# A recurrent scan in two halves: beta of one half by broadcast DMA, v products ahead, one outer product moved in front of the other half's beta spread

## The chip, the cores and the metric

The kernel runs on one core of a Trainium2 chip. The metric is the device time of one execution in microseconds; the time before is 7654.54 us, the median of 3 runs (7653.83 to 7661.63).

## The reference

The kernel computes four layers on 32 sequences of 512 steps with 256 features: a recurrent attention layer, a routed feed-forward layer, a small attention layer over the features, and the feed-forward layer again. The change is in the first, whose core is (8 heads, 32 x 32 state for each):

```python
xp = silu(x @ W_in.T)
k, v, q = proj(W_k), proj(W_v), proj(W_q)          # of xp, [batch, t, head, 32]
beta = sigmoid(proj(W_beta) + b_beta)
def step(S, inp):                                  # 512 steps, one behind the other
    k, v, q, beta = inp
    kn = k / (norm(k) + 1e-6)
    retrieved = einsum('bhij,bhj->bhi', S, kn)
    delta = v - retrieved
    S = tanh(beta[..., None] * S + delta[..., None] * kn[..., None, :])
    Sq = einsum('bhij,bhj->bhi', S, q)
    return S, Sq * silu(Sq)
```

## The kernel before

The program is a chain of phases with a barrier between them. `project_phase` makes k, q, v and beta and stores them in device memory; `scan_phase` walks the 512 steps; the other phases (not touched) follow.

**The projection** goes over 32 tiles of four sequences by 128 steps. v and beta land together in a tile `vb` (float32); three bfloat16 parts of it whose sum is the value are made by two casts on ScalarE (lines 720 and 724) and two subtractions on VectorE (lines 630 and 634), and stored from one buffer `parts` (line 503) as `v_rows` and `b_rows`. `first_part` waits until the last tile's parts are stored. TensorE goes through k, v and beta of two sequences, the input product of the next tile, q, the other two sequences, the transposes of k and those of the tile after next.

**The scan** splits the 32 sequences in two halves u = 0 and 1, whose state is a tile of 128 x 1024 float32 each, in SBUF, in two copies that take turns. A step of one half is:

- `spread_beta` (line 216): two TensorE products spread beta's parts over `acc[:, u]` in PSUM, once the squash of the step before has read `acc`;
- `scale` (line 297): VectorE multiplies `acc` by the state, in place;
- `retrieve` (lines 223 and 226): four products spread v into `ret`, four with the negated k (`kz`) on the state take the retrieved value off;
- `delta` (line 299): VectorE masks `ret` into `dm`;
- `outer` (line 244): four products of `kr` (k laid out by rows, zeros elsewhere) and `dm` are added to `acc`;
- `squash` (line 312): ScalarE writes tanh of `acc` as the new state;
- `readout` (line 234) and its copy to `qo` (line 316) of the new state.

Each engine runs its instructions in the order of the code; semaphores join the engines. TensorE's order, written out by hand, interleaves the halves: spread 1, outer 0, retrieve 1, readout 1, spread 0 (of the next step), outer 1, retrieve 0, readout 0. VectorE's is scale 0, delta 0, scale 1, delta 1. GpSimd makes `kz`, `qz` and `kr` for a block of 8 steps one block ahead (`expand`, 16 instructions, lines 192, 194 and 198). SyncE's queue issues all DMAs: at the end of a block the rows of the block after next, in every fourth block a chunk of k, q and k's rows, and the stores of the block. A loop body holds 64 steps.

Of the kernel before, what the change touches and what calls it, by code (L numbers as in the profile page):

```python
# [49 lines left out]
def scan_phase(nc, kT, qT, kN, vR, bR, cell, T):  # L50
# [4 lines left out]
    with ExitStack() as ctx:  # L55
# [6 lines left out]
        krow = sb("krow", [P, 2, TC, 2, 32])  # L62
# [3 lines left out]
        rows = sb("rows", [P, 2, TS, 2, 512], BF16)  # L66
# [6 lines left out]
        row4 = sb("row4", [P, 2, 4, 2, 8])  # L73
        rowaq = sb("rowaq", [P, 2, 4])
# [6 lines left out]
        consts_made, masks_done, rows_cleared = map(sem, ("s_cmade", "s_masks", "s_rclear"))  # L81
        state_ready = [sem(f"s_state{u}") for u in (0, 1)]
        beta_ready = [sem(f"s_beta{u}") for u in (0, 1)]
# [7 lines left out]
        rows_loaded = [sem(f"s_rows{e}") for e in (0, 1)]  # L91
        stored = [sem(f"s_stored{e}") for e in (0, 1)]
        expanded, passed = map(sem, ("s_exp", "s_pass"))
        AHEAD = 16
        EX = 16
        CONSTS = 21
        LOADS = 6 * 16
        ROWLOADS, STORES = 5 * 16, 8 * 16
# [5 lines left out]
        def _(sp):  # L104
            def load_chunk(c, r):
                now, part, at = bass.ds(c * TC, TC), bass.ds(c // (P // TC), 1), bass.ds(c % (P // TC) * TC, TC)
                sp.dma_start(kbuf[:, r], kT[part, :, :, at].rearrange("o p g t -> p (o g) t")).then_inc(loaded[r], 16)
                sp.dma_start(qbuf[:, r], qT[part, :, :, at].rearrange("o p g t -> p (o g) t")).then_inc(loaded[r], 16)
                for z in range(4):
                    sp.dma_start(krow[32 * z:32 * z + 32, r], kN[now].rearrange("t (u z) (r j) -> r t u z j", u=2, j=32)[:, :, :, z]  # L110
                                 ).then_inc(loaded[r], 16)

            def load_rows(m, e):
                now = bass.ds(m * TS, TS)
                sp.dma_start(rows[12:60, e, :, :, 0:256], vR[now].rearrange("t u z k c -> (z k) (t u) c")).then_inc(rows_loaded[e], 16)
                for w in (0, 1):
                    for h in (0, 1):
                        sp.dma_start(rows[64 * w:64 * w + 12, e, :, :, 256 * h:256 * h + 256].rearrange("k t u c -> k (t u) c"),
                                     bR[now, :, 2 * w + h].rearrange("t u k c -> k (t u) c")).then_inc(rows_loaded[e], 16)
# [18 lines left out]
            load_chunk(0, 0)  # L138
            sp.wait_ge(rows_cleared, 2)
            load_rows(0, 0)  # L140
            load_rows(1, 1)
            load_chunk(1, 1)
            with sp.Fori(0, NS // 8 - 1) as n:
                for k in range(8):
                    after(n * 8 + k, k % 2, True, (n * 2 + 2 + k // 4, k // 4) if k % 4 == 2 else None)
            for m in range(NS - 8, NS):
                after(m, m % 2, m + 2 < NS, None)
# [9 lines left out]
        def _(pool):  # L157
# [5 lines left out]
            nc.gpsimd.memset(row4[:].rearrange("p a q w c -> p (a q w c)"), 0.0).then_inc(consts_made, 1)  # L163
# [3 lines left out]
            pool.wait_ge(consts_made, 5)  # L167
            select(headq[:], [[-32, 4]], 0, 1, ALU.is_ge, 0.0)
            for a in (0, 1):
                select(row4[:, a], [[-1, 4], [-64, 2], [-4, 8]], -32 * a, 1, ALU.not_equal, 1.0)  # L170
            select(col4[:], [[-32, 4], [-4, 8]], 0, 1, ALU.is_ge, 0.0)
            pool.wait_ge(consts_made, 9)
            select(headq[:], [[32, 4]], 31, -1, ALU.is_ge, 0.0)
            select(col4[:], [[32, 4], [4, 8]], 3, -1, ALU.is_ge, 0.0)
            for s in range(3):
                pool.wait_ge(consts_made, 11 + 3 * s)
                select(spread_v[:].rearrange("p (z c q) -> p z c q", z=4, c=8), [[-12, 4], [0, 8], [-1, 4]], -12 - 4 * s, 1, ALU.not_equal, 1.0)
                for w in (0, 1):
                    if w:
                        pool.wait_ge(consts_made, 13 + 3 * s)  # L180
# [3 lines left out]
            pool.wait_ge(masks_done, 3)  # L184

            def expand(m, r, k, e):
# [9 lines left out]
                for a in (0, 1):  # L196
# [4 lines left out]
            with pool.Fori(0, NS // 8) as n:  # L201
# [6 lines left out]
        def _(pe):  # L208
# [3 lines left out]
            def spread_beta(u, t, e, k):  # L212

                pe.wait_ge(state_ready[u], t + 1)
                for w in (0, 1):
                    mm = nc.tensor.matmul(acc[:, u, 512 * w:512 * w + 512], spread_b[64 * w:64 * w + 64], rows[64 * w:64 * w + 64, e, k, u],  # L216
                                          start=True, stop=False, skip_group_check=True)
                mm.then_inc(beta_ready[u], 1)

            def retrieve(u, t, par, e, k):  # L220

                for z in range(4):
                    nc.tensor.matmul(ret[32 * z:32 * z + 32, u, 0:256], spread_v[:, 32 * z:32 * z + 32], rows[:, e, k, u, 0:256],
                                     start=True, stop=False, skip_group_check=True)
# [48 lines left out]
            spread_beta(0, 0, 0, 0)  # L273
# [10 lines left out]
        def _(dve):  # L284
            for u in (0, 1):
                nc.vector.memset(state[:, 0, u], 0.0).then_inc(state_ready[u], 1)
            for e in (0, 1):
                nc.vector.memset(rows[:, e], 0.0).then_inc(rows_cleared, 1)
            dve.wait_ge(consts_made, CONSTS)
            nc.vector.tensor_reduce(rowaq[:].rearrange("p a q -> p (a q)"), row4[:].rearrange("p a q w c -> p (a q) (w c)"), AX_X, ALU.add).then_inc(masks_done, 1)  # L290
# [3 lines left out]
            def step(t, par):  # L294
                for u in (0, 1):
                    dve.wait_ge(beta_ready[u], t + 1)
                    nc.vector.tensor_tensor(acc[:, u], acc[:, u], state[:, par, u], ALU.mult).then_inc(scaled_ready[u], 1)  # L297
                    dve.wait_ge(ret_ready[u], t + 1)
                    nc.vector.tensor_tensor(dm[:, u].rearrange("p (c i) -> p c i", i=N), ret[:, u, 0:256].rearrange("p (c i) -> p c i", i=N),  # L299
                                            colm[:].unsqueeze(2).to_broadcast([P, 8, N]), ALU.mult).then_inc(delta_ready[u], 1)  # L300

            with dve.Fori(0, NS // LOOP) as n:
                for s in range(LOOP * TS):
                    step(n * LOOP * TS + s, s % 2)
# [85 lines left out]
def project_phase(nc, x, W_in, W_k, W_v, W_q, W_beta, b_beta, kT, qT, kN, vR, bR, T):  # L390
# [3 lines left out]
    with ExitStack() as ctx:  # L394
# [28 lines left out]
        parts = sb("parts", [P, 3, 2048], BF16)  # L423
# [15 lines left out]
        k_stored, q_stored, kn_stored, vb_stored = map(sem, ("s_kst", "s_qst", "s_knst", "s_vbst"))  # L439
# [28 lines left out]
        def _(sp):  # L468
# [28 lines left out]
            def store_parts(B, tt):  # L497
# [1616 lines left out]
```

## Time and profile before

| what | value |
|---|---|
| median of 3 runs | 7654.54 us |
| profiled execution | 7662.13 us, span 7660.4 us |
| TensorE products busy | 6777.0 us (88%) |
| VectorE busy | 4670.2 us (61%) |
| ScalarE busy | 3835.0 us (50%) |
| GpSimd busy | 2945.7 us (38%) |
| scaling in the scan, line 297 | 1024 times, 1233 ns; idle before it 481.9 us |
| squash, line 312 | 1024 times, 1024 ns; idle before it 1020.1 us |
| expansions on GpSimd, lines 192, 194, 198 | 2562, 2051 and 1582 ns each |

Busy time of an engine is an average over phases with different limits, and a busy TensorE is not one at its peak, since its products overlap. In the scan no engine is busy all the time; what sets the step there is read from the timeline, by following each start to what it waited for. The profiled execution took 7.6 us more than the median of the runs.

### The profile page before, as it was taken

What the parts mean: (1) busy time and instruction counts of PE and PEld (TensorE: products, weight loads), DVE (VectorE), ACT (ScalarE), POOL (GpSimd) and SP (SyncE); (2) the same over time, 40 slices, a digit from 0 to 9 for tenths busy, and PEclk for the clock granted to TensorE, in tenths of its full rate; (3) what the DMA queues carried; (4) which work ended last, traced back from release to release, by engine and by line L of the source; (5) the groups of instructions that cost most, each with busy time, mean ns of one, the idle gap of its engine ahead of it and who ended that gap; (6) DMA issues with size and microseconds to landing.
All of it is one profiled execution on the core that took longest, in us unless ns stands there. A gap on an engine that the chain in (4) does not pass through costs nothing. (4 is left out here: it accounts for less than half of the span.)

```text
span 7660.4 us, 158862 instructions
## 1 busy us (share of the span) xinstructions
PE 6777.0 (88%) x56168; PEld 3698.8 (48%) x56168; DVE 4670.2 (61%) x7496; ACT 3835.0 (50%) x6068; POOL 2945.7 (38%) x2820
## 2 busy tenths in 40 slices
PE   8888699999999999989549978899999999973699
PEld 4444355555555555547336645333333333342466
DVE  6666566666666666658541146677777777765311
ACT  4555355555555555556522134466666666644211
POOL 0000677777777777741114300122222222220243
PEclk9999899999999999999769999899999999986799
DMA  4554443333432334227311146433333333252111
GB/s 134 165 156 155 69 60 44 46 45 41 62 46 40 45 46 55 36 43 217 110 35 58 49 149 207 134 87 84 83 88 82 85 84 83 75 186 83 43 58 44
DMA packets 1238752, 653.47 MB, mean 85 GB/s; under 512 B 650422, under 2 KB 1213116, under 8 KB 1238332
## 3 DMA queue, kind: packets, MB, share of 16 engines
q1 hardware_dynamic: 1219900, 597.26, 32.9%
q0 software_dynamic: 18432, 50.36, 2.1%
q8 instruction: 295, 4.83, 0.3%
q14 instruction: 125, 1.02, 0.1%
HBM read 360.34 MB, written 285.51 MB: 84 GB/s over the span
## 5 line engine op out<-in xcount | busy, mean ns | idle before, releaser
L312 ACT ACTIVATE state<-acc 128x1024 f32<-128x1024 f32 x1024 | 1048.8, 1024 | 1020.1 <-PE acc L244 1020.1
L297 DVE TENSOR_TENSOR acc<-acc,state 128x1024 f32<-128x1024 f32 x1024 | 1262.5, 1233 | 481.9 <-PE acc L216 462.0
L1994 DVE TENSOR_REDUCE atmx<-atqp 128x2 f32<-128x1024 f32 x1024 | 1252.6, 1224 | 404.1 <-PE atqp L1913 350.5
L2048 ACT ACTIVATE atal<-atkp 128x512 f32<-128x512 f32 x2048 | 1114.1, 599 | 681.3 <-PE atkp L1922 679.9
L244 PE MATMUL acc<-dm,kr 64*128 64x256 f32 x8192 | 1131.0, 392 | 17.7 <-issue 15.8
L192 POOL TENSOR_SCALAR kz<-kbuf,negq 128x512 f32<-128x512 f32 x256 | 655.8, 2562 | 638.9 <-PE acc L244 625.2
L244 PEld LDWEIGHTS acc<-dm,kr 64*128 64x128 f32 x8192 | 786.5, 187 | 88.6 <-issue 19.3
L1892 POOL TENSOR_SCALAR_AFFINE_SELECT atlow<-atal 128x512 f32<-128x512 f32 x512 | 324.8, 634 | 1214.1 <-ACT atal L2048 1214.1
L198 POOL TENSOR_SCALAR kr<-krow,rowaq 128x512 f32<-128x512 f32 x512 | 790.9, 1582 | 0.0
L1922 PE MATMUL atkp<-atqk 99*128 99x512 bf16 x2048 | 692.6, 387 | 53.5 <-DMA atqk<-atrow 3.7
L299 DVE TENSOR_TENSOR dm<-ret,colm 128x256 f32<-128x256 f32 x1024 | 435.1, 425 | 424.0 <-PE ret L226 424.0
L1913 PE MATMUL atqp<-atqk 96*128 96x512 bf16 x2048 | 619.6, 384 | 24.4 <-DMA atqk<-qk_dram 20.5
L234 PE MATMUL sq<-state,qz 128*32 128x256 f32 x8208 | 623.9, 381 | 0.5 <-ACT state L312 0.5
L226 PE MATMUL ret<-state,kz 128*32 128x256 f32 x8192 | 622.6, 381 | 0.0
L194 POOL TENSOR_SCALAR qz<-qbuf,headq 128x512 f32<-128x512 f32 x256 | 525.0, 2051 | 0.0
L216 PE MATMUL acc<-rows,spread_b 64*128 64x512 bf16 x2048 | 401.9, 389 | 134.4 <-POOL kr L198 71.6
L316 ACT COPY qo<-sq 128x256 f32<-128x256 f32 x1026 | 382.2, 373 | 177.2 <-PE sq L234 79.1
L216 PEld LDWEIGHTS acc<-rows,spread_b 64*128 64x128 bf16 x2048 | 98.5, 93 | 626.7 <-ACT state L312 510.5
L1934 PE MATMUL atpo<-atal,atone 128*32 128x512 f32 (+3 forms) x4096 | 382.3, 445 | 1.2 <-ACT atal L2048 1.0
L1922 PEld LDWEIGHTS atkp<-atqk 99*128 99x128 bf16 x2048 | 156.4, 96 | 467.6 <-ACT atal L2048 356.8
L234 PEld LDWEIGHTS sq<-state,qz 128*32 128x32 f32 x8208 | 247.1, 110 | 199.6 <-issue 3.6
L561 PE MATMUL p_vb<-w_vb,xp 128*128 128x512 f32 x512 | 268.6, 674 | 73.9 <-ACT vb L748 73.9
(356 smaller groups left out, 9607.9 us busy)
## 6 DMA issues: line engine op xcount, KB each, us to landing
qk_dram<-prparts SPq DMA_DIRECT2D x384, 128.0 KB
atqk<-qk_dram SPq DMA_DIRECT2D x256, 192.0 KB, 3.0
atqk<-qk_dram SPq DMA_DIRECT2D x256, 128.0 KB, 2.8
v_rows_dram<-parts SPq DMA_DIRECT2D x32, 768.0 KB, 4.2
b_rows_dram<-parts SPq DMA_DIRECT2D x32, 768.0 KB, 6.5
rows<-v_rows_dram SPq DMA_DIRECT2D x64, 384.0 KB
rows<-b_rows_dram SPq DMA_DIRECT2D x256, 96.0 KB
xt<-in_L_attn_a_x_dram SPq DMA_DIRECT2D x32, 512.0 KB, 6.2
```

What stands on the lines that cost most here:

```text
L192: nc.gpsimd.tensor_scalar(kz[:, e, :, :, q::4], kbuf[:, r, :, at].rearrange("p (g c) t -> p t g c", c=8), negq[:, q:q + 1], None, ALU.mult ...
L194: nc.gpsimd.tensor_scalar(qz[:, e, :, :, 8 * q:8 * q + 8], qbuf[:, r, :, at].rearrange("p (g c) t -> p t g c", c=8), headq[:, q:q + 1], No ...
L198: nc.gpsimd.tensor_scalar(kr[:, e, :, :, a, 32 * q:32 * q + 32], krow[:, r, at], rowaq[:, a, q:q + 1], None, ALU.mult).then_inc(expanded, 1)
L226: mm = nc.tensor.matmul(ret[32 * z:32 * z + 32, u, 0:256], kz[:, e, k, 4 * u + z], state[:, par, u, 256 * z:256 * z + 256], start=False, s ...
L234: mm = nc.tensor.matmul(sq[32 * z:32 * z + 32, u, 0:256], weights(4 * u + z), state[:, par, u, 256 * z:256 * z + 256], start=True, stop=Tr ...
L244: mm = nc.tensor.matmul(acc[:, u, 256 * z:256 * z + 256], kr[64 * w:64 * w + 64, e, k, u, a], dm[64 * w:64 * w + 64, u], start=False, stop ...
L297: nc.vector.tensor_tensor(acc[:, u], acc[:, u], state[:, par, u], ALU.mult).then_inc(scaled_ready[u], 1)
L312: nc.scalar.activation(state[:, 1 - par, u], acc[:, u], ACT.Tanh).then_inc(state_ready[u], 1)
L1913: mm = nc.tensor.matmul(qp[:, c % 2, s], qk[0:R3, r, 0, h, qb * P:qb * P + P], qk[0:R3, r, 1, h, :], start=True, stop=True)
L1922: nc.tensor.matmul(kp[:, w % 2], qk[0:R3 + 3, r, 1, h, kb * P:kb * P + P], qk[0:R3 + 3, r, 0, h, :], start=True, stop=True).then_inc(k_don ...
L1994: nc.vector.tensor_reduce(mx[:, e, 0, 2 * c:2 * c + 2], qp[:, c % 2], AX_X, ALU.max, negate=True).then_inc(mx_done, 1)
L2048: nc.scalar.activation(al[:, s, h], kp[:, w % 2], ACT.Exp).then_inc(ex_done, 1)
```

## The change

- Beta of half 0 is stored in full float32 by the projection (`b_full`) and read in the scan by DMAs that give each of 32 partitions the same 16 KB (`load_beta`, four for four steps, into one half of `beta0`). `scale` of half 0 multiplies `beta0` by the state, both in SBUF, and writes `acc`; that half has no spread.
- The spread of half 1 stands behind outer 0 on TensorE; the v products (`spread_values`) are taken out of `retrieve` and stand ahead of the outer product or behind the readout; `retrieve` now waits for the state.
- `kr` is cleared once, and its non-zero blocks come by DMA from k's rows, 16 of 128 pieces a block; GpSimd keeps 8 instructions a block. The first block's expansions are VectorE's.
- k and q chunks come in quarters; SyncE waits for the end of a block's outer products before it loads rows.
- The projection has two `parts` buffers; beta's parts are stored for half 1 alone.

The diff, cut to its core:

```diff
         @block.sync
+                for z in range(4):
+                    for q in range(4):
+                        sp.dma_start(kr[32 * z + q:32 * z + 32:4, e, :, :, z % 2, 32 * q:32 * q + 32].rearrange("c t u j -> c (t u) j"),
+                                     kN[now].rearrange("t (u z) (c q j) -> z q c (t u) j", u=2, q=4, j=32)[z, q]).then_inc(rows_loaded[e], 16)
+
+            def load_beta(m, r):
+                now = bass.ds(m * TS + 4 * r, 4)
+                for q in range(4):
+                    sp.dma_start(beta0[32 * q:32 * q + 32, r], bF[now, q].rearrange("t z c -> t (z c)").partition_broadcast(32)
+                                 ).then_inc(beta_loaded[r], 16)
...
-            def after(m, e, rows_ahead, chunk):
-
-                sp.wait_ge(ret_ready[1], m * TS + TS)
+            def block_ahead(m, e, beta_ahead, rows_ahead, chunk):
+
+                if beta_ahead:
+                    sp.wait_ge(scaled_ready[0], m * TS + 4)
+                    load_beta(m + 1, 0)
+                    sp.wait_ge(scaled_ready[0], m * TS + TS)
+                    load_beta(m + 1, 1)
+                sp.wait_ge(outer_ready[1], m * TS + TS + AHEAD)
...
         @block.gpsimd
-                for a in (0, 1):
-                    for q in range(4):
-                        nc.gpsimd.tensor_scalar(kr[:, e, :, :, a, 32 * q:32 * q + 32], krow[:, r, at],
-                                                rowaq[:, a, q:q + 1], None, ALU.mult).then_inc(expanded, 1)
...
         @block.tensor
+            def spread_values(u, e, k):
+
+                for z in range(4):
+                    nc.tensor.matmul(ret[32 * z:32 * z + 32, u, 0:256], spread_v[:, 32 * z:32 * z + 32], rows[u][:, e, k, 0:256],
+                                     start=True, stop=False, skip_group_check=True)
+
+            def retrieve(u, t, par, e, k):
 
                 pe.wait_ge(state_ready[u], t + 1)
...
-                    spread_beta(1, t, e, k)
                     outer(0, t, e, k)
+                    spread_beta(t, e, k)
                     retrieve(1, t, par, e, k)
                     readout(1, t, par, lambda g: qz[:, (s - 1) // TS % 2, (s - 1) % TS, g])
                     if not (last and s == LOOP * TS - 1):
...
-                        spread_beta(0, t + 1, e2, k2)
+                        spread_values(0, e2, k2)
                         outer(1, t, e, k)
                         retrieve(0, t + 1, 1 - par, e2, k2)
                         readout(0, t + 1, 1 - par, lambda g: qz[:, e, k, g])
+                        spread_values(1, e2, k2)
...
         @block.vector
+            def step(m, k, t, par):
+                if k % 4 == 0:
+                    dve.wait_ge(beta_loaded[k // 4], m * BETALOADS + BETALOADS)
+                dve.wait_ge(state_ready[0], t + 1)
+                nc.vector.tensor_tensor(acc[:, 0], beta0[:, k // 4, k % 4], state[:, par, 0], ALU.mult).then_inc(scaled_ready[0], 1)
+                delta(0, t)
+                dve.wait_ge(beta_ready, t + 1)
+                nc.vector.tensor_tensor(acc[:, 1], acc[:, 1], state[:, par, 1], ALU.mult).then_inc(scaled_ready[1], 1)
+                delta(1, t)
...
 def project_phase
-        parts = sb("parts", [P, 3, 2048], BF16)
+        parts = sb("parts", [P, 2, 3, 2048], BF16)
...
-            def first_part(n):
-                wait(act, vb_stored, n * 32)
+            def first_part(n, e, uses):
+                wait(act, vb_stored[e], uses * 32)
```

TensorE's order in the scan's loop before, one step, beginning with spread 1 (`rows,spread_b` is the beta spread, `rows,spread_v` the v products, `dm,kr` the outer product, `state,kz` the retrieval, `state,qz` the readout):

```order
L216 MATMUL acc<-rows,spread_b 128x512 x2
L244 MATMUL acc<-dm,kr 128x256 x4
L223 MATMUL ret<-rows,spread_v 32x256 x4
L226 MATMUL ret<-state,kz 32x256 x4
L234 MATMUL sq<-state,qz 32x256 x4
L214 REGISTER_ALU
L216 MATMUL acc<-rows,spread_b 128x512 x2
L244 MATMUL acc<-dm,kr 128x256 x4
L223 MATMUL ret<-rows,spread_v 32x256 x4
L226 MATMUL ret<-state,kz 32x256 x4
L234 MATMUL sq<-state,qz 32x256 x4
```

And the same step after the change, beginning with outer 0:

```order
L278 MATMUL acc<-dm,kr 128x256 x4
L239 MATMUL acc<-rows_vb,spread_b 128x512 x2
L260 MATMUL ret<-state,kz 32x256 x4
L268 MATMUL sq<-state,qz 32x256 x4
L253 MATMUL ret<-rows_v,spread_v 32x256 x4
L278 MATMUL acc<-dm,kr 128x256 x4
L258 REGISTER_ALU
L260 MATMUL ret<-state,kz 32x256 x4
L268 MATMUL sq<-state,qz 32x256 x4
L253 MATMUL ret<-rows_vb,spread_v 32x256 x4
```

The one beta spread that is left has moved from ahead of outer 0 to behind it, and the v products from behind each outer product to ahead of it.

VectorE's order in the loop before:

```order
L297 TENSOR_TENSOR acc<-acc,state 128x1024
L299 TENSOR_TENSOR dm<-ret,colm 128x256
L297 TENSOR_TENSOR acc<-acc,state 128x1024
L299 TENSOR_TENSOR dm<-ret,colm 128x256
L296 REGISTER_ALU
```

And after:

```order
L349 TENSOR_TENSOR acc<-beta,state 128x1024
L342 TENSOR_TENSOR dm<-ret,colm 128x256
L352 TENSOR_TENSOR acc<-acc,state 128x1024
L342 TENSOR_TENSOR dm<-ret,colm 128x256
L348 REGISTER_ALU
```

The order is the same; the first scaling takes beta from SBUF instead of `acc`.

## Rows read from the trace of the kernel before

**Rows 1.** Squashes of the scan by line: ns shortest/middle/longest, first and last start
```profile
L312 ACT ACTIVATE state<-acc x1024: 1024/1024/1032, 837.8 to 3398.1; 128x1024 f32<-128x1024 f32 x171
```

**Rows 2.** Timeline of the scan, two half steps (start, length, engine, line, operation)
```profile
2500.99 0.39 PE L216 MATMUL acc<-rows,spread_b 64*128 64x512 bf16 x2
...
2501.21 1.10 PE L244 MATMUL acc<-dm,kr 64*128 64x256 f32 x8
2501.42 1.23 DVE L297 TENSOR_TENSOR acc<-acc,state 128x1024 f32<-128x1024 f32 x1 [0.39 <-PE acc L216]
...
2502.24 0.29 PE L223 MATMUL ret<-rows,spread_v 128*32 128x256 bf16 x4
...
2502.34 1.02 ACT L312 ACTIVATE state<-acc 128x1024 f32<-128x1024 f32 x1 [0.94 <-PE acc L244]
2502.36 0.60 PE L226 MATMUL ret<-state,kz 128*32 128x256 f32 x8
...
2502.79 0.61 PE L234 MATMUL sq<-state,qz 128*32 128x256 f32 x8
2503.04 0.42 DVE L299 TENSOR_TENSOR dm<-ret,colm 128x256 f32<-128x256 f32 x1 [0.39 <-PE ret L226]
...
2503.42 0.39 PE L216 MATMUL acc<-rows,spread_b 64*128 64x512 bf16 x2
```

**Rows 3.** Timeline where VectorE came late once
```profile
3085.46 1.23 DVE L297 TENSOR_TENSOR acc<-acc,state 128x1024 f32<-128x1024 f32 x1 [2.75 <-issue]
3086.60 0.41 DVE L299 TENSOR_TENSOR dm<-ret,colm 128x256 f32<-128x256 f32 x1
...
3087.16 1.13 PE L244 MATMUL acc<-dm,kr 64*128 64x256 f32 x8 [1.66 <-DVE dm L299]
...
3088.23 0.29 PE L223 MATMUL ret<-rows,spread_v 128*32 128x256 bf16 x4
```

**Rows 4.** Timeline of one projection tile, TensorE and the cast
```profile
302.05 3.62 PE L553 MATMUL p_k<-w_k,xp 128*128 128x256 f32 x16
...
305.50 3.60 PE L561 MATMUL p_vb<-w_vb,xp 128*128 128x512 f32 x8
...
309.06 1.90 ACT L720 CAST parts<-vb 128x2048 bf16<-128x2048 f32 x1 [4.92 <-DMA b_rows_dram<-parts]
...
312.37 3.60 PE L569 MATMUL p_turned<-xp,w_q 128*128 128x512 f32 x8
...
318.19 5.40 PE L561 MATMUL p_vb<-w_vb,xp 128*128 128x512 f32 x8 [2.23 <-ACT vb L748]
...
323.43 1.04 PE L577 MATMUL p_xp<-p_ident,kn 128*128 128x128 f32 x8
...
325.18 3.62 PE L553 MATMUL p_k<-w_k,xp 128*128 128x256 f32 x16
```

**Rows 5.** Waits of line 720, ScalarE's first cast: releaser, us, times
```profile
  DMA b_rows_dram<-parts: 152.9, 31
```

**Rows 6.** Line 2012 (both inputs in SBUF): length of one, min/median/max
```profile
L2012 DVE TENSOR_TENSOR atxt<-atxt,aton x128: 424/425/780, 4932.2 to 6721.2; 128x256 f32<-128x256 f32 x128
```

**Rows 7.** Timeline of attention, one of its two longest
```profile
6699.11 0.63 POOL L1892 TENSOR_SCALAR_AFFINE_SELECT atlow<-atal 128x512 f32<-128x512 f32 x1 [2.67 <-ACT atal L2048]
6699.24 0.78 DVE L2012 TENSOR_TENSOR atxt<-atxt,aton 128x256 f32<-128x256 f32 x1
```

**Rows 8.** Timeline of the scan's start
```profile
803.10 2.47 POOL L192 TENSOR_SCALAR kz<-kbuf,negq 128x512 f32<-128x512 f32 x1 [13.74 <-DMA krow<-kN_dram]
...
832.94 0.61 PE L216 MATMUL acc<-rows,spread_b 64*128 64x512 bf16 x2 [71.55 <-POOL kr L198]
```

**Rows 9.** SyncE's queue in one block of the scan: DMA issues
```profile
2530.21 5.79 SPq L123 DMA_DIRECT2D cell_dram<-qo  x8
```

**Rows 10.** Windows of the scan and of a weight load (last columns clock, DMA share, GB/s)
```profile
2000.00:2500.00 500.00, 477.89 (x5896) 265.16 (x5896) 325.65 (x393) 273.85 (x393) 366.28 (x195) 0.98 0.36 48
...
3948.00:3950.00 2.00, 0.00 (x0) 0.00 (x0) 0.00 (x0) 0.00 (x0) 1.56 (x2) 0.50 0.94 352
```

More of the change, by code:

```diff
@@ L65, in scan_phase @@
         kr = sb("kr", [P, 2, TS, 2, 2, P])
-        rows = sb("rows", [P, 2, TS, 2, 512], BF16)
+        rows_v = sb("rows_v", [P, 2, TS, 256], BF16)
+        rows_vb = sb("rows_vb", [P, 2, TS, 512], BF16)
+        beta0 = sb("beta0", [P, 2, 4, 1024])
         dm = sb("dm", [P, 2, 256])
@@ L104, in _, with load_chunk @@
         def _(sp):
[L105 to L111, printed above, removed]
+            def load_chunk(c, r, quarters):
+                part, at = bass.ds(c // (P // TC), 1), bass.ds(c % (P // TC) * TC, TC)
+                for j in quarters:
+                    g = slice(16 * j, 16 * j + 16)
+                    sp.dma_start(kbuf[:, r, g], kT[part, :, g, at].rearrange("o p g t -> p (o g) t")).then_inc(loaded[r], 16)
+                    sp.dma_start(qbuf[:, r, g], qT[part, :, g, at].rearrange("o p g t -> p (o g) t")).then_inc(loaded[r], 16)
@@ L195, in expand @@
                                             headq[:, q:q + 1], None, ALU.mult).then_inc(expanded, 1)
-                for a in (0, 1):
-                    for q in range(4):
-                        nc.gpsimd.tensor_scalar(kr[:, e, :, :, a, 32 * q:32 * q + 32], krow[:, r, at],
-                                                rowaq[:, a, q:q + 1], None, ALU.mult).then_inc(expanded, 1)
-            with pool.Fori(0, NS // 8) as n:
+            for k in range(1, 8):
+                if k == 1:
+                    pool.wait_ge(loaded[0], LOADS)
+                if k == 4:
+                    pool.wait_ge(loaded[1], LOADS)
+                expand(k, k // 4, k, k % 2)
+            with pool.Fori(1, NS // 8) as n:
                 for k in range(8):
@@ L291, in _ @@
             nc.vector.tensor_reduce(colm[:], col4[:].rearrange("p z c -> p c z"), AX_X, ALU.add).then_inc(masks_done, 1)
             nc.vector.tensor_scalar(negq[:], headq[:], -1.0, None, ALU.mult).then_inc(masks_done, 1)
[L294 to L300, printed above, removed]
+            dve.wait_ge(masks_done, 2)
@@ new lines, in _ @@
+            dve.wait_ge(loaded[0], LOADS)
+            for q in range(4):
+                nc.vector.tensor_scalar(kz[:, 0, :, :, q::4], kbuf[:, 0, :, 0:TS].rearrange("p (g c) t -> p t g c", c=8),
+                                        negq[:, q:q + 1], None, ALU.mult).then_inc(expanded, 1)
+                nc.vector.tensor_scalar(qz[:, 0, :, :, 8 * q:8 * q + 8], qbuf[:, 0, :, 0:TS].rearrange("p (g c) t -> p t g c", c=8),
+                                        headq[:, q:q + 1], None, ALU.mult).then_inc(expanded, 1)
@@ L495, in store_q, with store_beta, store_parts, step @@
                 sp.dma_start(qT[tt, :, bass.ds(B * 8, 8)], q_out[:]).then_inc(q_stored, 16)
[L497 removed]
+            def store_beta(B, tt, u):
+                if u:
+                    sp.sem_inc(b_stored, 16)
+                else:
+                    sp.wait_ge(b_sig, B * 4 + tt + 1)
+                    sp.sem_inc(passed, 1)
+                    sp.dma_start(bF[tt * P:tt * P + P, :, bass.ds(B, 1)].rearrange("t q o c -> t q (o c)"),
+                                 vb[:, :, 1].rearrange("p q b c -> p q (b c)")).then_inc(b_stored, 16)
+            def store_parts(B, tt, u):
                 sp.wait_ge(part3, B * 4 + tt + 1)
                 sp.sem_inc(passed, 1)
[L500 to L505 removed]
+                part = parts[:, tt % 2].rearrange("p s (q x c) -> p (s q) x c", q=4, x=2)
+                at = vR[tt * P:tt * P + P, u, bass.ds(B - 4 * u, 1)]
+                sp.dma_start(at.rearrange("t z k c -> t (z k) c"), part[:, :, 0]).then_inc(vb_stored[tt % 2], 16)
+                if u:
+                    at = bR[tt * P:tt * P + P, bass.ds(B - 4, 1)]
+                    sp.dma_start(at.rearrange("t z k c -> t (z k) c"), part[:, :, 1]).then_inc(vb_stored[tt % 2], 16)
+                else:
+                    sp.sem_inc(vb_stored[tt % 2], 16)
+            def step(m, b, u):
                 before = (m + (b - 1) // 4, (b - 1) % 4)
@@ L509, in step @@
                 if valid(m, b - 1):
+                    store_beta(*before, u)
                     store_k(*before)
@@ L513, in step @@
                 if valid(m, b - 1):
-                    store_parts(*before)
+                    store_parts(*before, u)
                 if valid(m, b):
                     store_q(m, b)
-            steps(sp, step)
-            for s in (k_stored, q_stored, kn_stored, vb_stored):
-                sp.wait_ge(s, (32 if s is vb_stored else 16) * TILES)
+            for j in range(-3, 4):
+                step(j // 4, j % 4, 0)
+            with sp.Fori(1, 4) as m:
+                for b in range(4):
+                    step(m, b, 0)
+            for b in range(4):
+                step(4, b, int(b > 0))
+            with sp.Fori(5, TILES // 4 - 1) as m:
+                for b in range(4):
+                    step(m, b, 1)
+            for j in range(TILES - 4, TILES + 1):
+                step(j // 4, j % 4, 1)
+            for s in (k_stored, q_stored, kn_stored, b_stored, *vb_stored):
+                sp.wait_ge(s, 16 * TILES)
         @block.gpsimd
@@ L659, in put_b @@
                     wait(dve, rest1, n)
+                    wait(dve, b_stored, n * 16)
                 for b in (2 * h, 2 * h + 1):
```

129 lines of the change are left out of this document (70 added, 59 removed).

## The prediction, made before the changed kernel was run

> **What bounds the kernel now.** I read the busy table first, then the table of costliest groups by line, then the timeline of a few steps of the scan, since the two leading groups there (the squash on ScalarE, the scaling on VectorE) both idle "until TensorE". The scan runs from 837.8 to 3398.1 us [rows 1]: 1024 half steps, a third of the span. In its timeline each beta spread starts 2.43 us after the other half's [rows 2], so a step of two halves takes 4.87 us (unrounded) and 512 of them 2493 us. The other 67 us are a few stops at the loop's turns, which I leave as they are.
>
> What closes the 2.43 us is a ring [rows 2]: outer product at 2501.21, squash at 2502.34 (1.13 later), 1.02 us long, the beta spread of the same half at 2503.42 (0.06 behind it), and the other half's outer product 0.22 behind a spread (2500.99 to 2501.21). That is 1.13 + 1.02 + 0.06 + 0.22 = 2.43. A second ring is nearly as long: outer, 1.03 to the v products, 0.12 to the retrieval, 0.68 to the delta (2502.36 to 2503.04), 0.42 for it, and 0.15 from a delta's end to an outer product that waits for it (3087.01 to 3087.16, [rows 3]): 2.40. VectorE's scaling lies beside both: at 2501.42 it starts while the other half's outer product still streams.
>
> The projection before it takes 23.13 us a tile (302.05 to 325.18, [rows 4]). ScalarE's first cast waits 4.92 us for the store of the one parts buffer [rows 4], 152.9 us in 31 waits [rows 5], and TensorE then sits 2.23 us.
>
> **The scan, step by step.** Per step TensorE loses one spread (half 0's beta now comes by DMA into `beta0`). What matters more is order: it now issues outer 0, spread 1, retrieval 1, readout 1, v 0, outer 1, retrieval 0, readout 0, v 1. VectorE's order is scale 0, delta 0, scale 1, delta 1. Follow what must wait for what:
> - outer 0 to spread 1: TensorE is in order, so a whole outer product stands between. Behind an outer product that had waited for its delta the next work came at 3088.23 against 3087.16, 1.07 [rows 3].
> - spread 1 to scale 1: 0.43 (2500.99 to 2501.42, [rows 2]).
> - scale 1 to delta 1 on VectorE: 1.14 start to start (3085.46 to 3086.60, [rows 3]).
> - delta 1 to outer 1: 0.56 start to start (3086.60 to 3087.16, [rows 3]).
> - outer 1 to retrieval 0: again 1.07.
> - retrieval 0 to delta 0: 0.68 [rows 2].
> - delta 0 to the next outer 0: 0.56.
>
> The sum is 1.07 + 0.43 + 1.14 + 0.56 + 1.07 + 0.68 + 0.56 = 5.51 us a step. Each link is forced by data or by an engine's order, so nothing shortens it. The reason is the place of spread 1: before, it stood ahead of outer 0 and scale 1 ran under that product; now scale 1 (1.14) is in the ring in full. 5.51 - 4.87 = 0.64, times 512 is **+328 us**. With the 1.03 of [rows 2] for both outer products it is 5.43 and +287; with 0.05 more at two of the links, 5.61 and +379. I take 5.51, since both products now start behind a wait, as in [rows 3].
>
> Is anything else longer? TensorE's own work is 2 x 1.03 for the outer products, 0.22, 2 x 0.12, 2 x 0.43 for the retrievals (2502.36 to 2502.79) and as much for the readouts, which have the same shape: 4.24. It idles 1.27 a step. Spread 1 needs squash 1, ready 1.13 + 1.02 + 0.06 = 2.21 after outer 1, and stands 1.07 + 0.68 + 0.56 + 1.07 = 3.38 behind it. Scale 0 may start when delta 1 ends, 0.41 after its start; delta 0 could then start at 1.55, and its retrieval lets it at 0.56 + 1.07 + 0.68 = 2.31. So the beta that comes by DMA gives VectorE 0.76 us of slack and the ring nothing.
>
> The new scale 0 reads both inputs from SBUF, beside GpSimd's expansions. The only such pair before is line 2012: 425 ns as a rule, once 780 [rows 6]; in a long one it started at 6699.24, 0.13 us into a GpSimd instruction of 0.63, and took 0.78 [rows 7]. So it is held while GpSimd runs. An expansion takes up to about 2.5 us (2.47, [rows 8]); with 0.76 slack a hit costs at most 1.71. Eight a block take some 19 us, under three or four scalings. A scaling and then two expansions (4.6 us) fit a 5.51 us step, so after the first the pattern falls into step: I take **+10 us**, between 0 and 3 x 1.71 x 64 = +330. The Trainium skill has this as a rule (SBUF — State Buffer, "Who interferes with whom"): a VectorE instruction with two SBUF inputs contends with a GpSimd instruction that reads SBUF. The trace agrees, 0.78 against 0.42. [...]
>
> **The DMAs.** SyncE issues some 40 per block of 8 steps instead of 13 (and 6 more in every fourth block): 22 loads of rows, 8 of beta, 2 of chunks, 8 stores. At 5.79 / 8 = 0.72 us [rows 9] that is 29 us of a 44 us block. In its queue the beta load for the first four steps of the next block stands behind 32 others, some 23 us after the border, and must land by 41. The DMA share was 0.36 of a 39 us block [rows 10], 14 us; small pieces stay about as many. The beta adds 4.2 MB in 4 KB pieces; a weight load moved 352 GB/s at a share of 0.94 [rows 10], so 374 in full, 11 us. Together 25 of 44 us: **0**, with an upper end among the rivals. The Trainium skill speaks against it (SBUF — State Buffer, "Door 1: The DMA port swizzle"): a transfer to 32 partitions reaches half of the 16 ports. By that rule the beta would take 22 us, together 36 of 44, still hidden; no row before shows a load of this shape.
>
> **Start of the scan.** GpSimd's sixteen expansions run from 803.10 to 832.94 ahead of the first product [rows 8], 30 us. Now VectorE does eight, the rest comes by DMA behind 2.1 MB of beta and 22 small loads, and GpSimd's next eight run against VectorE's. Bounds 0 and -25: **-12 us**.
>
> **The projection.** With two parts buffers the 4.92 us wait goes, and what is late next is TensorE itself: 3.45 for k (302.05 to 305.50), four pieces of 3.435 (two lie between 305.50 and 312.37), 1.75 for both transposes (323.43 to 325.18), 18.94 in all [rows 4]. That is 4.19 less than 23.13, over 28 tiles in mid-flow **-117 us**; bounds -130 (31 tiles) and -60 (half of it, if VectorE's chain or a store takes its place). The new store of beta goes out right behind the sigmoid and is wanted some 8 us later.
>
> **Sum.** +328 + 10 - 12 - 117 = +209. The profiled execution took 7662.1, so 7871; the median of the runs is 7.6 lower: **7864 us**. Its own ends: +287 - 130 - 25 = +132 (7787) and +379 - 60 + 50 = +369 (8024).
>
> **The rivals.**
> - *The cut ring pays.* If scale 1 were not in series and TensorE's own 4.24 set the step, the scan would lose 0.63 x 512 = 322, with the -129 above 7204 us. For it: TensorE is the busiest engine. Against: it decides only from the point where spread 1 can start before outer 0 ends, and the instruction order forbids that. 3 in 100; another 2 for gains and losses that cancel.
> - *VectorE held by GpSimd.* If most scalings meet an expansion badly, half to all of the +330: about 8020 to 8180. For it: [rows 7]. Against: the slack of 0.76. 7 in 100.
> - *The beta comes late.* It costs from the point where 4.2 MB take over 30 us (140 GB/s). At 100 GB/s a block is 14 + 42 = 56 us, 12 more than 44, times 64: 8630. Many partitions read the same bytes, which nothing before does at this size. 5 in 100.
> - *The clock.* Behind 2.23 us of idling eight matmuls took 5.40 instead of 3.60 [rows 4], part of them at 1.2 instead of 2.4 GHz; behind 1.66 us an outer product kept its 1.13 [rows 3]. The new gaps are about 0.9 and 0.3. Were the scan slow throughout, two outer products and a retrieval would add 2.4 us a step: 9100. 3 in 100.
>
> The forecast as worked out has 80 in 100. A measurement here tells some 0.2% (15 us) from no change. Slower 95, same 2, faster 3 in 100. The range is 7790 to 8025: the forecast's own ends and the lower half of the second rival.
>
> **What would show it.** Right: outer 0 to outer 0 is 5.5 us; VectorE's scaling of half 1 waits for spread 1 and starts 1.5 us after outer 0; TensorE idles before both outer products until the delta; GpSimd's row expansions are gone with no effect; projection tiles 19 us apart with no wait for a parts store. Wrong: a step under 5.3 us (a link overlaps), VectorE idling until a DMA of beta, scalings of half 0 of 2 us and more in number, a granted clock well under the 0.98 of [rows 10].

## The result, and the profile after

The changed kernel takes 7808.7 us (median of 4 runs, 7806.4 to 7812.4) against 7654.2 before (4 runs): ratio 1.0202, 95% interval 1.0187 to 1.0218. It is 154 us slower; 7864 (7790 to 8025) was forecast. The profiled run took 7806.4 us (span 7804.4) against 7662.1, so 144 us are to be found in the traces.

First where they are. The line of the squashes by source, which answers to [rows 1]:

```profile
L365 ACT ACTIVATE state<-acc x1024: 1023/1024/1032, 695.8 to 3547.4; 128x1024 f32<-128x1024 f32 x171
```

The first squash comes 142 us sooner (837.8 before), the last 149 us later (3398.1 before), so the scan grew from 2560.3 to 2851.6 us, by 291; behind it another 5 us were gained. Now one step of the scan in the timeline of the changed kernel (start, length, engine, line, operation), which answers to [rows 2, 3]:

```profile
2402.52 1.14 PE L278 MATMUL acc<-dm,kr 64*128 64x256 f32 x8
2403.24 0.13 PEld L239 LDWEIGHTS acc<-rows_vb,spread_b 64*128 64x128 bf16 x2
...
2403.46 0.41 PE L239 MATMUL acc<-rows_vb,spread_b 64*128 64x512 bf16 x2
...
2403.80 0.64 PE L260 MATMUL ret<-state,kz 128*32 128x256 f32 x8
2403.91 1.23 DVE L352 TENSOR_TENSOR acc<-acc,state 128x1024 f32<-128x1024 f32 x1 [1.53 <-PE acc L239]
...
2405.05 0.41 DVE L342 TENSOR_TENSOR dm<-ret,colm 128x256 f32<-128x256 f32 x1
2405.38 1.23 DVE L349 TENSOR_TENSOR acc<-beta,state 128x1024 f32<-128x1024 f32 x1
2405.44 3.56 POOL L212 TENSOR_SCALAR kz<-kbuf,negq 128x512 f32<-128x512 f32 x1
...
2405.61 1.14 PE L278 MATMUL acc<-dm,kr 64*128 64x256 f32 x8 [0.63 <-DVE dm L342]
2406.67 0.64 PE L260 MATMUL ret<-state,kz 128*32 128x256 f32 x8
...
2407.38 0.42 DVE L342 TENSOR_TENSOR dm<-ret,colm 128x256 f32<-128x256 f32 x1 [0.78 <-PE ret L260]
```

The next outer product of half 0 starts at 2407.95, 5.43 us after that of 2402.52. The links can be read off: outer 0 to spread 1 0.94, to scale 1 0.45, to delta 1 1.14, to outer 1 0.56, to retrieval 0 1.06, to delta 0 0.71, to outer 0 0.57. They add up to the step, so they are the ring. Retrieval 1 stands at 2403.80 and its result waits for VectorE, which is in scale 1 until 2405.05. 512 x (5.43 - 4.87) = 287 of the 291 us.

The same by line, 1500 to 3000 us (busy, mean ns, then idle time ahead and what ended it):

```profile
L278 PE MATMUL acc<-dm,kr 64*128 64x256 f32 x4296 | 614.1, 401 | 222.2 <-DVE dm L342 196.6
L212 POOL TENSOR_SCALAR kz<-kbuf,negq 128x512 f32<-128x512 f32 x136 | 421.0, 3096 | 837.1 <-PE acc L278 837.1
L349 DVE TENSOR_TENSOR acc<-beta,state 128x1024 f32<-128x1024 f32 x269 | 330.3, 1228 | 32.1 <-issue 32.1
L352 DVE TENSOR_TENSOR acc<-acc,state 128x1024 f32<-128x1024 f32 x268 | 330.2, 1232 | 423.8 <-PE acc L239 423.8
```

Scale 1 (L352) waits 1.5 us a step for its spread, scale 0 (L349) for nothing but the loop's turns, and never for beta's DMA. Three of the 512 scalings of half 0 are longer than 1.4 us; the longest stands in an expansion of GpSimd:

```profile
2938.27 2.61 POOL L212 TENSOR_SCALAR kz<-kbuf,negq 128x512 f32<-128x512 f32 x1
2938.50 1.99 DVE L349 TENSOR_TENSOR acc<-beta,state 128x1024 f32<-128x1024 f32 x1
```

SyncE's queue in one block of 8 steps, which answers to [rows 9]:

```profile
2429.67 1.77 SPq L118 DMA_DIRECT2D rows_vb<-b_rows_dram  x4
2431.63 15.31 SPq L122 DMA_DIRECT2D kr<-kN_dram  x16
...
2449.37 6.87 SPq L133 DMA_DIRECT2D cell_dram<-qo  x8
2456.43 1.97 SPq L128 DMA_DIRECT2D beta<-b_full_dram  x4
...
2467.84 2.02 SPq L128 DMA_DIRECT2D beta<-b_full_dram  x4
```

A load of `kr` takes SyncE 0.96 us, a store 0.86 and a beta load 0.5, with the small gaps between them. The 40 issues of the block come to some 30 us. Between the two groups of beta loads SyncE waits for VectorE to finish the block's last scalings, since their half of `beta0` is still read, and ahead of the rows it waits for TensorE. In 1500 to 3000 us (total, times, longest):

```profile
SPq L128 <- DVE acc L349: 303.7, 33, 14.7
SPq L115 <- PE acc L278: 100.4, 33, 3.5
```

So SyncE waits 404 of 1500 us: its queue is not full in this kernel.

The window that answers to [rows 10], and one of 19 us in which beta's pieces are moved (last columns: clock, DMA share, GB/s):

```profile
2000.00:2500.00 500.00, 421.34 (x5134) 242.64 (x5132) 276.25 (x354) 247.09 (x354) 222.10 (x89) 0.98 0.69 132
...
2645.00:2664.00 19.00, 16.71 (x208) 9.81 (x206) 10.48 (x14) 9.77 (x14) 1.66 (x1) 1.00 1.03 215
```

While beta moves, the DMA engines are busy all the time, at 215 GB/s.

The projection's tiles, which answer to [rows 4]: the first of each tile's two vb products stands 18.94 us behind that of the tile before, and the cast waits for no store (5.8 us in all, for the sigmoid).

```profile
302.59 3.60 PE L640 MATMUL p_vb<-w_vb,xp 128*128 128x512 f32 x8
...
321.53 3.60 PE L640 MATMUL p_vb<-w_vb,xp 128*128 128x512 f32 x8
```

Its loads for the scan begin at 656.18 instead of 783.18, 127 us sooner. The scan's first product follows 35.4 us later and not 49.8; what it waits for is no longer GpSimd [rows 8] but the last of 16 loads of kr, issued from 674.51 to 690.0:

```profile
691.57 0.61 PE L246 MATMUL acc<-rows_vb,spread_b 64*128 64x512 bf16 x2 [55.87 <-DMA kr<-kN_dram]
```

So 291 - 127 - 15 - 5 = 144.

### The profile page after: what moved, and what is told of

The parts are those of the page before. It is cut to its first block and busy times, and to the rows that moved or that the text cites. A ratio compares the mean times of both kernels' runs of the same rounds, so it can differ in the third digit from the quotient of the medians.

```text
span 7804.4 us, 160794 instructions
## 1 busy us (share of the span) xinstructions
PE 6664.8 (85%) x55146; PEld 3704.2 (47%) x55146; DVE 4581.1 (59%) x7507; ACT 3837.2 (49%) x6068; POOL 2286.7 (29%) x2297
## 5 line engine op out<-in xcount | busy, mean ns | idle before, releaser
L278 PE MATMUL acc<-dm,kr 64*128 64x256 f32 x8192 | 1171.5, 401 | 419.2 <-DVE dm L342 370.0
L212 POOL TENSOR_SCALAR kz<-kbuf,negq 128x512 f32<-128x512 f32 x252 | 784.8, 3114 | 1555.4 <-PE acc L278 1532.2
L352 DVE TENSOR_TENSOR acc<-acc,state 128x1024 f32<-128x1024 f32 x512 | 630.9, 1232 | 805.3 <-PE acc L239 805.3
L349 DVE TENSOR_TENSOR acc<-beta,state 128x1024 f32<-128x1024 f32 x512 | 627.9, 1226 | 70.1 <-issue 55.8
L260 PE MATMUL ret<-state,kz 128*32 128x256 f32 x8192 | 659.2, 393 | 0.0
L268 PEld LDWEIGHTS sq<-state,qz 128*32 128x32 f32 x8208 | 269.1, 111 | 179.0 <-issue 4.3
L260 PEld LDWEIGHTS ret<-state,kz 128*32 128x32 f32 x8192 | 162.8, 108 | 388.5 <-issue 388.4
L1993 PEld LDWEIGHTS atqp<-atqk 96*128 96x128 bf16 x2048 | 196.0, 98 | 189.7 <-issue 23.8
L1626 ACT ACTIVATE hbhid<-hbph,hbb1c 128x512 f32<-128x512 f32 x128 | 87.9, 687 | 350.6 <-PE hbph L1571 350.6
```

The costliest lines, as they stand in the source:

```text
L212: nc.gpsimd.tensor_scalar(kz[:, e, :, :, q::4], kbuf[:, r, :, at].rearrange("p (g c) t -> p t g c", c=8), negq[:, q:q + 1], None, ALU.mult ...
L260: mm = nc.tensor.matmul(ret[32 * z:32 * z + 32, u, 0:256], kz[:, e, k, 4 * u + z], state[:, par, u, 256 * z:256 * z + 256], start=False, s ...
L268: mm = nc.tensor.matmul(sq[32 * z:32 * z + 32, u, 0:256], weights(4 * u + z), state[:, par, u, 256 * z:256 * z + 256], start=True, stop=Tr ...
L278: mm = nc.tensor.matmul(acc[:, u, 256 * z:256 * z + 256], kr[64 * w:64 * w + 64, e, k, u, a], dm[64 * w:64 * w + 64, u], start=False, stop ...
L349: nc.vector.tensor_tensor(acc[:, 0], beta0[:, k // 4, k % 4], state[:, par, 0], ALU.mult).then_inc(scaled_ready[0], 1)
L352: nc.vector.tensor_tensor(acc[:, 1], acc[:, 1], state[:, par, 1], ALU.mult).then_inc(scaled_ready[1], 1)
```

## The experiments

The theory: spread 1 behind outer product 0 puts scale 1 into a ring of seven links, and nothing else in the scan costs. The rivals: beta's DMAs, VectorE held by GpSimd, TensorE's own length. Ratios are to the kernel before, timed on the same chip.

**The order alone.** In the kernel before:

```diff
-                    spread_beta(1, t, e, k)
                     outer(0, t, e, k)
+                    spread_beta(1, t, e, k)
```

> The kernel before with one edit: outer product 0 stands in front of spread 1; both betas by spread, v products in their old place, old projection. Theory: 0.94 + 0.45 + 1.14 + 0.56 + 1.06 + 0.12 (v products) + 0.71 + 0.57 = 5.55 us a step, 0.68 over 4.87, so +348: about 8002 us. Rival (a part of the 5.43 comes from the DMAs or from VectorE's scaling out of SBUF): the order alone gives clearly less, a step of 5.2 and +170.

7987.4 us, ratio 1.0435 (1.0419 to 1.0451): +335. Its timeline has a step of 5.53 us (2441.77 to 2447.30), with the links of the changed kernel and 0.12 for v products:

```profile
2444.21 1.13 PE L244 MATMUL acc<-dm,kr 64*128 64x256 f32 x8 [0.22 <-DVE dm L299]
2445.15 0.41 PE L216 MATMUL acc<-rows,spread_b 64*128 64x512 bf16 x2
...
2445.60 1.23 DVE L297 TENSOR_TENSOR acc<-acc,state 128x1024 f32<-128x1024 f32 x1 [1.53 <-PE acc L216]
...
2446.74 0.42 DVE L299 TENSOR_TENSOR dm<-ret,colm 128x256 f32<-128x256 f32 x1
```

The whole loss of the scan comes with two lines swapped, without a beta DMA, with GpSimd's 16 expansions and with both spreads.

**The v products put back** in front of each retrieval, the rest as changed:

```diff
             def retrieve(u, t, par, e, k):
+                spread_values(u, e, k)
                 pe.wait_ge(state_ready[u], t + 1)
```

> The changed kernel with each half's v products put back right in front of its retrieval. Theory: only those ahead of retrieval 0 lie in the ring (half 1's lie beside scale 1), so +0.12 a step, 5.55, and +61: about 7868 us. Rival (TensorE's own work sets the step): moving products changes nothing, 7806.

7878.0 us, +69 on the changed kernel. The step is 5.53 us (2441.36 to 2446.89): 0.10 x 512 = 51. The rest is at the loop's turns (every 64 steps), where TensorE now stops a second time, inside its outer product:

```profile
2168.36 1.44 PE L279 MATMUL acc<-dm,kr 64*128 64x256 f32 x5 [3.71 <-issue]
```

From the last squash before this turn to the first behind it 15.25 us pass (2155.00 to 2170.25), in the changed kernel 10.71 (2115.40 to 2126.11). Why TensorE stops there is open. So the ring makes the v products' place worth some 50 us; what the turns add is not the ring's.

**A second parts buffer, nothing else,** in the kernel before (`parts` and `vb_stored` doubled):

> The kernel before with a second parts buffer in the projection and nothing else changed. Theory: the projection loses 127 us as in the changed kernel, and the scan keeps its 4.87 us a step: about 7528 us. Rival (the projection also gained from the smaller stores, since half 0's beta no longer goes out in three parts): less than 100 us gained.

7535.7 us, ratio 0.9848 (0.9833 to 0.9863): 117 us less by medians. In its trace the scan's first load is issued at 656.08, as in the changed kernel. The projection's gain is this edit's alone, not the smaller stores'.

**The DMAs and the port.** The first kernel leaves the beta loads of the loop away, the second GpSimd's expansions from the third block on:

> The changed kernel without the beta loads in the loop: half 0's beta of the first eight steps is used for all 512, so 4.2 MB less a block of eight steps is moved. Theory (the DMAs are hidden): the step stays 5.43 and the time 7806 within 10. Rival (the loads hold up the ring by late rows or by contention): several us a block, 50 us or more less in all.

> The changed kernel without GpSimd's expansions from the third block on: k and q of the first two blocks are used throughout. Theory (VectorE is not held, GpSimd is the one that waits): scale 0 keeps 1.22 us and the time 7806 within 10. Rival (the port between VectorE and GpSimd costs part of the step): scale 0 gets shorter and the time falls by 50 us or more.

Without expansions 7806.1 us, no change, and scale 0 stays at 1.22 us. Without loads 7773.0 us, 36 less than the changed kernel, although the step is the same 5.43; "7806 within 10" missed. The scan is 45 us shorter (first squash at 707.4, last at 3513.9) and begins 12 us later. Most of the 45 is at the loop's turns. First the turn in the changed kernel, then that without beta loads:

```profile
2121.99 1.23 DVE L349 TENSOR_TENSOR acc<-beta,state 128x1024 f32<-128x1024 f32 x1 [7.91 <-issue]
...
2123.99 2.08 PE L278 MATMUL acc<-dm,kr 64*128 64x256 f32 x8 [7.51 <-DVE dm L342]
```

```profile
2109.62 1.23 DVE L344 TENSOR_TENSOR acc<-beta,state 128x1024 f32<-128x1024 f32 x1 [2.21 <-issue]
...
2113.11 1.16 PE L273 MATMUL acc<-dm,kr 64*128 64x256 f32 x4 [3.32 <-issue]
```

VectorE's next instruction comes 5.7 us later when beta is being loaded, and TensorE's outer product 4.2; seven turns at 4.2 are 29 of the 45 us. The trace shows no releaser ("issue"). The profile counts 7 packets of a kind "instruction" on the DMA engines between 2112 and 2126 us in the changed kernel, so that instructions come late behind beta's pieces would fit, but it was not tried by itself. The kernel before also has long turns: TensorE idles 4.92 and then 2.83 us at one, and 11.5 us pass from squash to squash (2117.80 to 2129.34). So against it nothing is lost at the turns.

**The size of the first link.** Outer 0 to spread 1 is 0.94, while retrievals and v products follow an outer product after 1.06. Two kernels ask why:

```diff
-                for w in (0, 1):
+                for w in (1, 0):
                     mm = nc.tensor.matmul(acc[:, 1, 512 * w:512 * w + 512], spread_b[64 * w:64 * w + 64], ...
```

> The changed kernel with the two matmuls of the spread issued in the other order: first the one on rows 64 to 127, then the one on rows 0 to 63. Theory (the spread starts at 0.94 instead of 1.06 because the last matmul of outer product 0 uses rows 64 to 127 and leaves rows 0 to 63 free): outer 0 to spread 1 becomes about 1.06, a step 5.55 and +61 if the other matmul can't overlap either, about 7868 us; at the least some of it. Rival (any work behind a product starts at 0.94 where its weights were loaded early): no change, 7806.

7812.3 us, no change, and 0.94 stays (2450.29 to 2451.23 in its timeline). Which half of the rows comes first doesn't matter.

```diff
-  ... spread_b[64 * w:64 * w + 64], rows_vb[64 * w:64 * w + 64, e, k],
+  ... spread_b[:], rows_vb[:, e, k],
```

> The changed kernel with both spread matmuls of half 1 over all 128 rows and not 64 (each half's beta then holds the sum of both). Streaming stays the same: 512 columns twice. In the changed kernel the spread, whose weights take 64 rows, starts 0.94 us after the outer product, while retrievals and v products with 128 rows start 1.06 behind one, and turning the spread's two matmuls round left it at 0.94. Theory (the rows of the weights decide): 1.07, a step of 5.56 instead of 5.43, so +0.13 x 512 = 66: about 7873 us. The two matmuls may also overlap less; then up to 0.2 more a step, 7975. Rival (bf16 or the loaded weights decide, not the rows): 0.94 and 7807.

7965.9 us, +157. Its timeline (one of the two spread matmuls has no record):

```profile
2443.20 1.13 PE L278 MATMUL acc<-dm,kr 64*128 64x256 f32 x8
2444.26 0.11 PEld L239 LDWEIGHTS acc<-rows_vb,spread_b 128*128 128x128 bf16 x2 [0.33 <-issue]
...
2444.91 1.23 DVE L352 TENSOR_TENSOR acc<-acc,state 128x1024 f32<-128x1024 f32 x1 [1.85 <-PE acc L239]
```

With 128 rows the weights are loaded 1.06 after the outer product's start, with 64 at 0.72 (2402.52 to 2403.24 above). Scale 1 starts at 1.71 instead of 1.39: the 0.32, times 512, is 164 of which 157 were measured. About 0.12 is the later start. The other 0.2 would be the two matmuls, side by side with 64 rows each (0.41 for both) and one behind the other with 128; with one record missing the trace doesn't show it directly.

**The spread back in front,** the DMA of beta and the v products kept. Beside it, no spread at all (both halves scaled out of SBUF by half 0's beta, so that SyncE waits for scale 1 before it loads over it), and the spread in front without beta loads:

```diff
+                    spread_beta(t, e, k)
                     outer(0, t, e, k)
-                    spread_beta(t, e, k)
```

> The changed kernel with the beta spread of half 1 put back in front of outer product 0; the DMA of half 0's beta and the v products ahead stay. Theory (the place of the spread puts scale 1 in series): the ring is then outer 1, 2.21 to the end of its squash, 0.22 for the spread, 1.06 from outer 0 to retrieval 1, 0.71 to delta 1, 0.57 to outer 1 = 4.77 us a step instead of 5.43, so 512 x 0.66 = 338 less: about 7470 us, faster than both kernels. Rival (the beta by DMA, or VectorE beside GpSimd, sets the step): it stays near 5.4 and 7800.

> The changed kernel without the beta spread of half 1: scale 1 takes half 0's beta out of SBUF (half 1 is so scaled by the wrong beta), as if both came by DMA; the bytes of that second load are left out. Theory: scale 1 leaves the ring, and what is left is twice outer product 1.06, retrieval to delta 0.71, delta to outer 0.57 = 4.68 us a step: 0.75 x 512 = 384 less, about 7422 us. Rival (VectorE's own order, scale 0, delta 0, scale 1, delta 1, holds the step): 5.0 or more, 7590.

> Spread in front of outer product 0 and no beta loads in the loop (half 0's beta of the first eight steps is used for all 512). In the run with the spread in front and the loads in place the step was 4.71 us, but VectorE waited for beta's DMA once a block. Theory (those waits are the whole rest): the scan is 512 x 4.71 and seven loop turns of about 4 us, 2440 us against 2852 in the changed kernel, so about 7395 us. Rival (TensorE's clock or another engine's wait holds that order back as well): 7500 or more.

7688.4, 7695.2 and 7411.9 us. The first two forecasts missed by 220 and 270 us, the third held. The steps themselves came as worked out or a little better: 4.71 for 4.77 (2402.71 to 2407.42 in the first) and 4.68 (2440.77 to 2445.45 in the second). But in most blocks there is a wait that the changed kernel hasn't; the rows by line, 1500 to 3000 us, of the first and of the second:

```profile
L349 DVE TENSOR_TENSOR acc<-beta,state 128x1024 f32<-128x1024 f32 x278 | 352.5, 1268 | 157.3 <-DMA beta<-b_full_dram 113.5 <-issue 34.0
```

```profile
L349 DVE TENSOR_TENSOR acc<-beta,state 128x1024 f32<-128x1024 f32 x277 | 355.5, 1283 | 159.9 <-DMA beta<-b_full_dram 126.7 <-issue 26.5
```

277.5 steps in 1500 us make 43.2 us a block, some 42 without the loop's turns, where 8 x 4.71 is 37.7. So the loads want some 42 us a block in this order, and cost 277 us there (7688.4 - 7411.9). One block of the first kernel shows how: SyncE, VectorE, and the window of the wait.

```profile
2629.31 0.32 SPq L115 DMA_DIRECT2D rows_v<-v_rows_dram  x1
...
2659.87 1.97 SPq L128 DMA_DIRECT2D beta<-b_full_dram  x4
...
2673.83 1.23 DVE L349 TENSOR_TENSOR acc<-beta,state 128x1024 f32<-128x1024 f32 x1 [7.00 <-DMA beta<-b_full_dram]
```

```profile
2663.00:2673.00 10.00, 6.50 (x84) 3.26 (x80) 2.48 (x4) 4.18 (x6) 0.00 (x0) 1.00 1.03 224
```

It is a chain: the rows may be loaded only when the block's last outer product is done; their issues, the chunks' and the stores' take 30.6 us; only then comes beta, and the scaling that needs it starts 14.0 us behind its first issue, with the DMA engines full at 224 GB/s. The changed kernel has the same chain. There the scaling comes 13.3 us behind the first beta issue (2642.01 to 2655.34) and doesn't wait: the ring of 5.43 (43.4 a block) just covered it.

**What is short in that order, SyncE's queue or the DMA engines?** Two edits on top of the spread in front: SyncE issues half 0's beta for the next block ahead of the kr loads; then also ScalarE issues the 8 read-out stores, one behind each copy in the next block's first four steps (only there does the `store` line go).

```diff
             def block_ahead(m, e, beta_ahead, rows_ahead, chunk):
-                    sp.wait_ge(scaled_ready[0], m * TS + 4)
-                    load_beta(m + 1, 0)
 ...
-                store(m, e)
+                if rows_ahead:
+                    sp.wait_ge(scaled_ready[0], m * TS + TS + 4)
+                    load_beta(m + 2, 0)
+                    load_kr(m + 2, e)
```

> Spread in front of outer product 0, all loads kept, but SyncE issues half 0's beta for the next block's first four steps right behind step 4, ahead of the 16 loads of kr, and not behind them and the stores. Theory (SyncE's issues, about 40 us a block, are the limit, against 37.7 us that 8 steps want): VectorE's waits for beta get shorter, a block comes to 40 us: 7688 less 64 x 2 to 3 us, about 7530. Rival (the DMA engines themselves are full): the same bytes take the same time, 7688.

> As the run before it (spread in front, beta ahead of kr), and the 8 stores of the read-out rows of a block are issued by ScalarE, one behind each copy in the next block's first four steps. Theory (SyncE's issues are the limit): 33 us of them a block fit in 37.7, no wait for beta is left, and ScalarE's 0.94 us of idling before a squash holds an issue of 0.7 to 0.9: about 7430 us. Rivals: the DMA engines are full, 7600 or more; or a store's issue delays the squash, up to 8 x 0.9 us a block, 7700 or more.

The reordering: 7697.3 us where 7530 was forecast, no gain. VectorE's wait for beta is nearly gone, but TensorE now waits for kr (its waits, 1500 to 3000 us: total, times, longest):

```profile
PE ret L262 <- DMA kr<-kN_dram: 87.0, 29, 5.1
```

Here SyncE's queue is nearly full: it waits only 63 of 1500 us (in the kernel with the spread in front 237), and the load of q behind the beta loads now holds it for 8 us, where it took 1.15 in the changed kernel:

```profile
2425.45 8.30 SPq L110 DMA_DIRECT2D qbuf<-qT_dram  x1
```

The stores on ScalarE: 7484.0 us where 7430 was forecast, ratio 0.977 (0.9754 to 0.9787), faster than both kernels and than the second parts buffer alone. The window of 2000 to 2500 us of both, the reordering first:

```profile
2000.00:2500.00 500.00, 446.47 (x5346) 250.58 (x5340) 309.32 (x369) 256.72 (x370) 213.20 (x94) 0.96 0.73 135
```

```profile
2000.00:2500.00 500.00, 474.94 (x5908) 270.76 (x5900) 342.27 (x408) 283.47 (x408) 233.43 (x103) 0.99 0.83 151
```

The DMA engines' share rose from 0.73 to 0.83 when SyncE had 8 issues less. Over the block it was SyncE's stream of issues that held the time, not the bytes; the engines are full only while beta moves. ScalarE in that kernel:

```profile
2409.91 0.37 ACT L370 COPY qo<-sq 128x256 f32<-128x256 f32 x1
...
2410.05 0.57 ACTq L376 DMA_DIRECT2D cell_dram<-qo  x1
2411.26 1.02 ACT L366 ACTIVATE state<-acc 128x1024 f32<-128x1024 f32 x1 [0.98 <-PE acc L279]
```

An issue takes it 0.57 us, and the squash behind it still waits for TensorE, as without one, so it is hidden. Somewhat over half of what still parts 7484 from 7412 is the loop's turns (VectorE idles 42.1 us for them in 1500 us, 12.9 without beta loads, so some 40 us over seven turns); the rest is not placed.

## Why the prediction came out as it did

The likeliest case was the one that happened, with its mechanism. 55 us of its size were off; the largest miss is in the ring's first link. That the DMAs stay hidden came out right with hardly any margin, and at about half the rate assumed for beta's load, so that part was luck.

- *The ring*, +328 forecast, 291 measured. All seven links are there in the forecast order, and the order alone gives them. The mis-sized term is the first link: 1.07 was taken from v products behind an outer product [rows 3], whose weights have 128 rows; the spread's have 64 and it follows after 0.94. That is 0.13 x 512 = 67 too much. The other links came 0.05 longer together (26 too little), and the turns 4 us. The lower end, 5.43, was the step to the hundredth, but for another reason: 1.03 for both outer products, where 0.94 and 1.06 are true.
- *VectorE and GpSimd*, +10 forecast, 0 measured. [rows 7] had shown VectorE held; here scale 0 has a mean of 1.228 us, and GpSimd's kz expansion takes 3.10 instead of some 2.5 us [rows 8]. Where it starts 0.06 us behind a scaling it is the one that waits; nobody waits for it. The Trainium skill (SBUF — State Buffer, "Who interferes with whom") has the two contend, and this trace agrees on both sides: GpSimd pays as a rule, but 3 of 512 scalings that started early in an expansion were held too, up to 1.99 us. Scalings that started with 1.5 us or less of an expansion left kept their 1.22. So a held one, as in [rows 7], is real, and that it was rare here is a matter of the phase; with the spread in front the mean rises to 1.268.
- *The DMAs*, 0 forecast. The time came out so, but two terms of the working were off. The mis-sized one is beta's rate: its 4.2 MB a block were put at 374 GB/s and 11 us; at the 215 measured, with the DMA engines full, they take some 20, and the 22 that the prediction sets beside its own 11 came nearer. The other is when beta is issued: 30 us after the block's border (2611.9 to 2642.0) and not 23, since a load of `kr` takes SyncE 0.96 us and a store 0.86, where 0.72 was taken for all. The sum of all issues, 29 us forecast and some 30 measured, held, as beta's own issues are short. So 13.3 us were left for a load that took 12 to 14 where VectorE waited for it, in the kernel with the spread in front.
- *The start of the scan*, -12 forecast, -14 measured; *the projection*, -117 forecast, -127 measured: the tiles are the 18.94 us worked out, and more than the 28 in mid-flow gained (31 x 4.19 is 130).
- *The cut ring pays* fell, but not only by the instruction order: with the order mended, the loads would have taken most of the gain (7688 against 7470).
- *The clock* stayed at 0.98; outer products behind the 0.63 us gaps keep 1.14. Only behind a loop's turn does one take 2.08, after 7.51 us of idling and with 0.50 granted (2124 to 2126 us).

## What to carry to other kernels

When an instruction is moved on an in-order engine, write out the ring through every engine that waits for it: taking 0.22 us of work off the busiest engine cost 0.56 us a step here, because 1.14 us of another engine's work lost its cover. What a load costs is asked along its whole chain: what its issue waits for, which issues stand ahead of it in its queue, and how long its bytes take; and it is asked against the step that is hoped for, not the slow one that hides it. A row that merges several issues can hold a wait between them, so a queue is called full only when its own waits are gone. Edits that come together are timed apart: one buffer alone gave 117 us, the rest took 270.

## What the runs showed of the hardware that was not expected

- Work with 64-row weights follows an outer product after 0.94 us, with 128-row weights after 1.06, in either order of the row halves. With 128 rows the spread's two matmuls cost 0.32 us a step more, 0.12 of it the later start.
- VectorE reading two SBUF operands beside GpSimd: an expansion that starts 0.06 us behind a scaling takes 3.56 us instead of 2.5, and the scaling keeps its 1.22. A scaling that starts 0.23 us into an expansion takes 1.99, one that starts with 1.5 us or less of it left 1.22.
- Loads that give 32 partitions the same bytes, in 4 KB pieces, move 215 GB/s with all DMA engines busy, where a weight load moved 352 at 0.94 [rows 10].
- SyncE is busy 0.96 us with each 16 KB load of `kr` and 0.5 with each 512 KB load of beta: the cost of an issue doesn't follow its bytes. Eight stores moved to ScalarE, 0.57 us each, were hidden in its idle time and brought 213 us.
- A loop's turn costs VectorE 7.9 us while beta is loaded and 2.2 us without it. The kernel before has long turns too (TensorE 4.92 and 2.83 us), with its DMA engines 0.36 busy on the average, so what sets them is open.
